# Readerless matmuls, reordered TensorE queues and row-half pairs in an eight-layer sequence kernel

## Chip, cores and metric

The kernel runs on one core of one Trainium2 chip, in float32 throughout. The metric is the device time of one execution in microseconds; the kernel before was run three times. Beside those runs one execution was profiled, and every time inside the kernel below comes from that one.

## What is computed

The input is `x` of 8 sequences x 256 tokens x 128 channels (2048 tokens, one of 16 tiles of 128 tokens at a time). Eight layers follow, and each one ends in `x = layernorm(x + layer(x))` over the 128 channels:

```python
x = _layernorm(x + _L0_attn_ref(x, ...))   # 0: linear attention, 16 heads, softmax of q and of k
x = _layernorm(x + _L0_ffn_ref(x, ...))    # 1: gelu(x @ w1 + b1) @ w2 + b2, 512 hidden
x = _layernorm(x + _L1_attn_ref(x, ...))   # 2: q (k^T v) with 16 heads of 64, no softmax
x = _layernorm(x + _L1_ffn_ref(x, ...))    # 3: mixture of experts
x = _layernorm(x + _L2_attn_ref(x, ...))   # 4: long convolution by a Fourier transform
x = _layernorm(x + _L2_ffn_ref(x, ...))    # 5: ternary weights, quantised activations
x = _layernorm(x + _L3_attn_ref(x, ...))   # 6: state-space layer (SSD)
x = _layernorm(x + _L3_ffn_ref(x, ...))    # 7: token mixing, sigmoid(r) * (relu(k)^2 @ Wv)
```

The parts that the change touches, cut to their core:

```python
# 3: 8 experts, 448 hidden units = 3 blocks of 128 and a tail of 64, 80 slots for each expert and sequence
router_logits = x @ gate_w.T
...                                        # softmax, top 2, position of each token in its expert's 80 slots
h1 = jnp.einsum('ebcm,emh->ebch', dispatch, w1)
h3 = jnp.einsum('ebcm,emh->ebch', dispatch, w3)
expert_out = jnp.einsum('ebch,ehm->ebcm', jax.nn.silu(h1) * h3, w2)
# 5
gamma = jnp.max(jnp.abs(xn))               # over all tokens and channels
xq = jnp.clip(xn * QB / gamma, -QB + EPS, QB - EPS)
# 6
zxbcdt = u @ W_in.T                        # z, x|B|C, dt (4 columns)
dt = jax.nn.softplus(zxbcdt[..., D_INNER + CONV_DIM:] + dt_bias)
xc = lax.conv_general_dilated(...)         # causal, 4 taps for each channel
...                                        # chunks, decays, states, gate, rms norm, out projection
```

## The kernel before

The 16 tiles are worked in four chunks of four tiles (`NC` = 4, a chunk is 512 tokens and one PSUM bank of 512 columns). Each engine has its own program, written out by hand in the order in which it runs; semaphores carry every dependence, and there is no planner. So a step that is not ready holds up all that stands behind it on its engine.

A layer goes so: `x_transpose(level, c)` (L1534) turns the four tiles of chunk c by four transposes into PSUM bank c; ScalarE copies them to `xT` (`xT_out`, L743); TensorE multiplies; the result lands in PSUM; VectorE adds it to `x_tok` and takes the statistics (`ln_stats`, L1114 to L1119; for layer 7 L1111 and L1112); GpSimd makes reciprocal deviations (`ln_rstd`, L565 to L568); VectorE (L1124) or ScalarE (L748) normalises. Nearly every float32 matmul is two instructions of TensorE, a transpose is one.

Names that the steps below use:

- `keep_clock(n)` (L1724 to L1726) is n matmuls of 512 columns into PSUM bank 6 that nothing reads. Before, it stands at four places: 2 after layer 2's last product, 3 and 1 around the router's mask, 2 after layer 5.
- Layer 1: `hidden0(c)` (L1642) transposes chunk c, waits for its copy and makes the hidden units; `out0(c)` (L1649) is the second product. The order is hidden0(0), hidden0(1), out0(0), hidden0(2), out0(1), hidden0(3), out0(2), out0(3). Then 16 matmuls of 64 rows (L1664) make layer 2's `l1B`: eight on rows 0 to 63, then eight on rows 64 to 127, banks 4 to 7 in turn, and ScalarE copies each bank (L799).
- Router: `x_transpose(3, c)` and `router(c - 1)` (L1743, four matmuls of 8 columns) take turns; then two transposes of the convolution kernel (L1756, L1757), `router(3)`, `keep_clock(3)`. VectorE makes the mask in a chain of small operations (L1237 to L1255), TensorE counts positions (L1762 to L1764), then VectorE builds the dispatch matrices.
- Experts: TensorE does for each expert eight units (hidden block by half of the slots, 320 columns; L1827 for w1, L1830 for w3), and after the first two units of the next expert `expert_out` (L1802): for each half of the slots four blocks of hidden units, the last of them the tail of 64, padded by zeros to 128 rows. The zeros are written by GpSimd (L627, L632).
- Layer 4: `u_in(c)` (L1865) projects; VectorE adds the bias (`u_out`, L1304); `transform(hb)` (L1877) is two pairs of matmuls of 512 columns; VectorE multiplies spectra (L1314), GpSimd adds them (L661), TensorE turns them back. On GpSimd `add_bias(4, c)` (L559) stands right behind layer 3's reciprocal deviations.
- Layer 5: transposes of `xh` (L1534), then a maximum over everything: VectorE's L1332 and L1368, a transpose (L1918), VectorE again, a matmul (L1920).
- Layer 6: `project_x` (L1941), `conv_bc` (L1953), `project_dt` (L1959, 16 matmuls of 4 columns), `project_z` (L1971); VectorE's convolution `taps(c, k)` is one operation L1391 and three L1393. Then the loop over p = 2b + half for the eight sequences b: `first_state` (L2013), `decays` (L2007), `scores` (L1995), the products (L2088) behind VectorE's L1468, `state_y` (L2018), `y_transpose` (L2027), for b = 3, 5, 7 `out3` (L2040). VectorE does taps(3, 0) and taps(3, 1) in this loop, whole, at b = 1 and b = 2. GpSimd's large operations there are L678 and L713.
- Layer 7: `key` (L2106, L2107), `receptance` (L2115, L2117), `value` (L2125).

## Time and profile before

| what | value |
|---|---|
| three runs, median (lowest to highest) | 531.16 us (528.29 to 531.96) |
| the profiled execution: its own time | 534.42 us |
| its span in the profile | 532.7 us |
| busy in that span: TensorE, VectorE, ScalarE, GpSimd | 461.2, 324.6, 217.7, 208.1 us |
| granted TensorE clock, mean over the span | 0.94 of 2.4 GHz |

The profile divides the span into instructions by engine, with the source line, and gives what ended the idle time ahead of each. The chain of waits is followed back from the last instruction. The granted clock has two levels here, 1.0 (2.4 GHz) and 0.5 (1.2 GHz); a stretch between the two holds some of each.

### The profile page before, as it was taken

What the parts mean: (1) busy time and instruction counts of PE and PEld (TensorE: products, weight loads), DVE (VectorE), ACT (ScalarE), POOL (GpSimd) and SP (SyncE); (2) the same over time, 40 slices, a digit from 0 to 9 for tenths busy, and PEclk for the clock granted to TensorE, in tenths of its full rate; (3) what the DMA queues carried; (4) which work ended last, traced back from release to release, by engine and by line L of the source; (5) the groups of instructions that cost most, each with busy time, mean ns of one, the idle gap of its engine ahead of it and who ended that gap; (6) DMA issues with size and microseconds to landing.
All of it is one profiled execution on the core that took longest, in us unless ns stands there. A gap on an engine that the chain in (4) does not pass through costs nothing.

```text
span 532.7 us, 7313 instructions
## 1 busy us (share of the span) xinstructions
PE 461.2 (87%) x2501; PEld 336.1 (63%) x2501; DVE 324.6 (61%) x866; ACT 217.7 (41%) x433; POOL 208.1 (39%) x276
## 2 busy tenths in 40 slices
PE   3878999999978799999999999687279997999892
PEld 2547578667766576666666699356156655676772
DVE  1687765199564794333332216687596969767584
ACT  1234632695350256333333222005534862473434
POOL 3596696100050797000000013586340325665534
PEclk9999899999986999999999999889578998899897
DMA  5930000300000000212121000000000000000002
GB/s 135 254 74 1 1 0 2 105 2 2 1 0 0 0 2 1 52 52 53 52 53 52 2 1 0 2 0 2 0 0 2 0 0 1 2 0 2 1 1 79
DMA packets 23020, 13.17 MB, mean 25 GB/s; under 512 B 5820, under 2 KB 22600, under 8 KB 22984
## 3 DMA queue, kind: packets, MB, share of 16 engines
q1 hardware_dynamic: 22984, 12.71, 9.0%
q8 instruction: 20, 0.33, 0.3%
q14 instruction: 16, 0.13, 0.1%
HBM read 11.66 MB, written 1.05 MB: 24 GB/s over the span
## 4 chain that ended last, share of the span: by engine, by line
PE 65%; DVE 16%; POOL 6%; ACT 5%; issue 4%; DMA 1%; SPq 1%; POOLq 0%; ACTq 0%; DVEq 0%
PE ps L1802 7%; PE ps L1827 6%; PE ps L1830 5%; DVE arena_b L1393 3%; PE ps L1855 3%; PE ps L1642 3%; PE ps L1684 3%; PE ps L1649 3%; PE ps L2007 3%; PE ps L1702 2%; PE ps L1692 2%; PE ps L2088 2%; PE ps L1778 2%; PE ps L1877 2%; PE ps L1534 2%
## 5 line engine op out<-in xcount | busy, mean ns | idle before, releaser
L565 POOL TENSOR_SCALAR nmr<-mv 128x4 f32<-128x4 f32 x32 | 7.6, 239 | 209.9 <-DVE mv L1119 208.8
L1295 DVE TENSOR_TENSOR arena_a<-ps,arena_b 128x320 f32<-128x320 f32 (+1 forms) x64 | 31.4, 492 | 65.1 <-PE ps L1830 55.5
L891 ACT ACTIVATE arena_b<-ps 128x320 f32<-128x320 f32 (+1 forms) x64 | 27.7, 435 | 59.9 <-PE ps L1827 59.9
L1827 PE MATMUL ps<-arena_b,arena_a 128*128 128x320 f32 x128 | 45.5, 437 | 2.0 <-DVE arena_a L1295 1.0
L1124 DVE TENSOR_SCALAR x_tok<-x_tok,mv,rstd 128x128 f32<-128x128 f32 x78 | 34.8, 507 | 18.5 <-POOL nmr L568 17.7
L1114 DVE TENSOR_TENSOR x_tok<-ps,x_tok 128x512 f32<-128x512 f32 x20 | 13.6, 679 | 40.7 <-PE ps L1855 20.1
L1802 PE MATMUL ps<-arena_a 128*128 128x320 f32 x128 | 35.9, 433 | 0.6 <-DVE arena_a L1295 0.6
L567 POOL TENSOR_TENSOR rstd<-rstd,mhalf 128x4 f32<-128x4 f32 x32 | 34.6, 1080 | 2.7
L636 POOL TENSOR_TENSOR arena_a<-arena_a 128x640 f32<-128x640 f32 x16 | 27.4, 1747 | 18.6 <-DVE arena_a L1268 15.1
L1830 PE MATMUL ps<-arena_b,arena_a 128*128 128x320 f32 x96 | 33.7, 432 | 0.0
L1219 DVE SCALAR_TENSOR_TENSOR arena_a<-arena_a 128x128 f32<-128x128 f32 x126 | 33.2, 346 | 0.0
L1827 PEld LDWEIGHTS ps<-arena_b,arena_a 128*128 128x128 f32 x128 | 23.5, 190 | 14.3 <-issue 4.3
L1802 PEld LDWEIGHTS ps<-arena_a 128*128 128x128 f32 x128 | 24.2, 190 | 11.1 <-DVE arena_a L1295 1.1
L748 ACT ACTIVATE x_tok<-x_tok,nmr,rstd 128x128 f32<-128x128 f32 x50 | 20.7, 482 | 24.9 <-POOL nmr L568 24.9
L743 ACT ACTIVATE xT<-ps 128x512 f32<-128x512 f32 x24 | 14.0, 594 | 36.0 <-PE ps L1534 36.0
L1393 DVE SCALAR_TENSOR_TENSOR arena_b<-arena_a,cols,arena_b 128x510 f32<-128x510 f32 (+2 forms) x27 | 28.1, 1041 | 0.9
L1116 DVE BATCH_NORM_STATS2 bn<-x_tok 128x6 f32<-128x128 f32 x128 | 27.9, 281 | 1.1
L1534 PE MATMUL ps<-ident,x_tok 128*128 128x128 f32 x112 | 20.7, 320 | 9.0 <-ACT x_tok L748 4.0
L1534 PEld LDWEIGHTS ps<-ident,x_tok 128*128 128x128 f32 x112 | 16.3, 171 | 16.2 <-issue 5.9
L678 POOL TENSOR_TENSOR arena_a<-tri,arena_b 128x1024 f32<-128x1024 f32 x8 | 17.9, 2236 | 14.5 <-DVE arena_b L1412 14.5
L1268 DVE TENSOR_TENSOR arena_a<-iota_slot,arena_a 128x640 f32<-128x640 f32 x16 | 23.5, 1510 | 0.0
L1830 PEld LDWEIGHTS ps<-arena_b,arena_a 128*128 128x128 f32 x96 | 18.2, 190 | 7.6
(290 smaller groups left out, 1081.0 us busy)
## 6 DMA issues: line engine op xcount, KB each, us to landing
arena_a<-in_L_ffn_w SPq DMA_DIRECT2D x16, 192.0 KB, 3.1
arena_a<-in_L_ffn_w SPq DMA_DIRECT2D x8, 224.0 KB, 2.3
x_tok<-in_L_attn_x SPq DMA_DIRECT2D x4, 256.0 KB, 8.1
out<-x_tok SPq DMA_DIRECT2D x4, 256.0 KB, 2.3
arena_a<-in_L_ffn_w SPq DMA_DIRECT2D x2, 256.0 KB, 6.6
arena_a<-in_L_attn_W_q SPq DMA_DIRECT2D x1, 512.0 KB, 5.4
arena_a<-in_L_attn_W_k SPq DMA_DIRECT2D x1, 512.0 KB, 6.6
arena_a<-in_L_attn_W_v SPq DMA_DIRECT2D x1, 512.0 KB, 6.4
```

What stands on the lines that cost most here:

```text
L567: link(g.tensor_tensor(scale[:, t], scale[:, t], mhalf[:, t], ALU.pow))
L636: g.tensor_tensor(comb[:, t % 4].rearrange("p (e s) -> p e s", s=CAP), disp[:, t % 4], r_pr[:, t, :].unsqueeze(2).broadcast_to([P, EXPERTS ...
L891: a.activation(esil[dst, n % 2, :], ps[src, 4 + n % 2, 0:HALF_SLOTS], ACT.Silu).then_inc(s_sil, 1)
L1116: ins = v.bn_stats(bn[:, i, :], x_tok[:, i, :])
L1124: ins = v.tensor_scalar(dst[:, i, :], x_tok[:, i, :], stats[:, i, 0:1], scale[:, i:i + 1], ALU.subtract, ALU.mult)
L1219: ins = v.scalar_tensor_tensor(out=kT[:, i], in0=kexp[:, q, :], scalar=kW[:, i, q:q + 1], in1=kT[:, i], op0=ALU.mult, op1=ALU.add)
L1295: v.tensor_tensor(eh[r, e % 2, j, HALF_SLOTS * hb:HALF_SLOTS * (hb + 1)], ps[r, (6 if full else 4) + m % 2, 0:HALF_SLOTS], esil[r, m % 2, ...
L1393: ins = v.scalar_tensor_tensor(out=acc[:, :, j:SEQ], in0=src[:, :, 0:SEQ - j], scalar=cols[:, 9 + 4 * k - j:10 + 4 * k - j], in1=acc[:, :, ...
L1534: mm = te.transpose(ps[:, c, P * i:P * (i + 1)], src[:, CT * c + i, :], ident[:])
L1802: mm = te.matmul(ps[:, 2 * (e % 2) + hb, 0:HALF_SLOTS], ew2[e % 2][:, j, :], eh[:, e % 2, j, HALF_SLOTS * hb:HALF_SLOTS * (hb + 1)], start ...
L1827: te.matmul(ps[:, 4 + n % 2, 0:HALF_SLOTS], ew13[e % 2][:, P * j:P * (j + 1)], rhs, start=True, stop=True).then_inc(s_eh1, 1)
L1830: te.matmul(ps[:, 6 + n % 2, 0:HALF_SLOTS], ew13[e % 2][:, P * (NFB + j):P * (NFB + j + 1)], rhs, start=True, stop=True).then_inc(s_eh3, 1)
```

## The change

1. `keep_clock` gets more calls and a choice of bank: one after each of the first three transposes of the router (3), 6 for 3 and 3 for 1 around the mask; in layer 4 one after u_in(1), one after u_in(2), two after u_in(3); in layer 5 none, one, two and three after its four transposes and one behind the transpose of the maximum; in layer 6 one ahead of project_x(0) and one ahead of the last products of the loop.
2. The router's products come after its transposes as far as they may: T0, T1, R0, T2, T3, R1, R2, R3, and the two kernel transposes after them.
3. Layer 1: the transposes of chunk c + 1 stand ahead of out0(c - 1). The `l1B` matmuls alternate between rows 0 to 63 and rows 64 to 127, and ScalarE copies in the order in which the banks fill.
4. Experts: for one half of the slots the tail's hidden units lie on rows 64 to 127, for the other on rows 0 to 63, without zeros; w1's and w2's tail are loaded twice (7 DMAs for each expert, was 5). `expert_out` does the six full products first and then the two tails of 64 rows one behind the other. GpSimd's four memsets and the wait for them go.
5. GpSimd waits at two places until the normalisation before is complete, ahead of its large operations of layer 1 and ahead of add_bias(4, c).
6. Layer 6: project_dt is cut in four, one piece behind each of four blocks of project_x; the eight operations of taps(3, k) go one to each p from 0 to 7 (`tap3`).
7. Layer 7: value(2) stands ahead of receptance(3).

```diff
@@ experts' weights
-                                 (ew13[e % 2][:, EXP_HID + TAIL:2 * EXP_HID], I["L1_ffn_w3"][e][:, 0:FULL]),
+                                 (ew13[e % 2][:, EXP_HID + TAIL:W13 - FULL], I["L1_ffn_w1"][e][:, FULL:EXP_HID]),
+                                 (ew13[e % 2][:, W13 - FULL:W13], I["L1_ffn_w3"][e][:, 0:FULL]),
...
+                                 (ew2[e % 2][0:TAIL, NFB - 1, :], w2[FULL:EXP_HID, :]),
@@ GpSimd
                 add_bias(1, c, 1)
+                if c == 0:
+                    pool.wait_ge(s_xtok, normalised(0, NC - 1))
...
-            for r in range(2):
-                g.memset(ew2[r][0:P - TAIL, NFB - 1, :], 0.0).then_inc(s_zero, 1)
...
             pool.wait_ge(s_four, 48)
+            pool.wait_ge(s_xtok, normalised(3, NC - 1))
             for c in range(NC):
                 add_bias(4, c, 2)
@@ VectorE
+            def tap3(step):
+                k, j = divmod(step, 4)
...
+                if j == 0:
+                    dve.wait_ge(s_raw, 8 + k)
+                    ins = v.tensor_scalar(acc, src, cols[:, 9 + 4 * k:10 + 4 * k], cols[:, 3 + k:4 + k], ALU.mult, ALU.add)
+                else:
+                    ins = v.scalar_tensor_tensor(out=acc[:, :, j:SEQ], in0=src[:, :, 0:SEQ - j],
+                                                 scalar=cols[:, 9 + 4 * k - j:10 + 4 * k - j],
+                                                 in1=acc[:, :, j:SEQ], op0=ALU.mult, op1=ALU.add)
...
-                    if b in (1, 2):
-                        taps(3, b - 1)
...
+                if p < 8:
+                    tap3(p)
@@ TensorE, layer 1
             for c in range(NC + 1):
                 if c < NC:
                     hidden0(c)
+                if c + 1 < NC:
+                    x_transpose(1, c + 1)
                 if c >= 1:
                     out0(c - 1)
...
+            for k in range(2):
                 for i in range(4):
+                    pair = 4 * k + i
+                    for half in range(2):
+                        r = half_rows(2 * half)
+                        mm = te.matmul(ps[:, 4 + k + 2 * half, P * i:P * (i + 1)], l1w[r, 2, pair, :],
+                                       wT[r, WO1 + P * pair:WO1 + P * (pair + 1)], start=True, stop=True)
@@ router
-            for c in range(NC):
-                x_transpose(3, c)
-                if c:
-                    router(c - 1)
+            x_transpose(3, 0)
+            keep_clock(1)
+            x_transpose(3, 1)
+            keep_clock(1)
+            router(0)
+            x_transpose(3, 2)
+            keep_clock(1)
+            x_transpose(3, 3)
+            router(1)
+            router(2)
+            router(3)
...
-            router(NC - 1)
-            keep_clock(3)
+            keep_clock(6)
             pe.wait_ge(s_mask, 1)
...
-            keep_clock(1)
+            keep_clock(3)
             pe.wait_ge(s_pos, 1)
@@ expert_out
                 for hb in range(2):
-                    for j in range(NFB):
-                        mm = te.matmul(ps[:, 2 * (e % 2) + hb, 0:HALF_SLOTS], ew2[e % 2][:, j, :],
-                                       eh[:, e % 2, j, HALF_SLOTS * hb:HALF_SLOTS * (hb + 1)],
-                                       start=(j == 0), stop=(j == NFB - 1))
-                    mm.then_inc(s_eop, 1)
+                    for j in range(NFB - 1):
+                        te.matmul(ps[:, 2 * (e % 2) + hb, 0:HALF_SLOTS], ew2[e % 2][:, j, :],
+                                  eh[:, e % 2, j, HALF_SLOTS * hb:HALF_SLOTS * (hb + 1)],
+                                  start=(j == 0), stop=False)
+                for hb in range(2):
+                    r = tail_rows(1 - hb)
+                    te.matmul(ps[:, 2 * (e % 2) + hb, 0:HALF_SLOTS], ew2[e % 2][r, NFB - 1, :],
+                              eh[r, e % 2, NFB - 1, HALF_SLOTS * hb:HALF_SLOTS * (hb + 1)],
+                              start=False, stop=True).then_inc(s_eop, 1)
@@ layers 4 to 7
             u_in(1)
+            keep_clock(1)
             x_transpose(4, 2)
             u_in(2)
+            keep_clock(1)
             x_transpose(4, 3)
             transform(0)
             u_in(3)
+            keep_clock(2, 0)
             transform(1)
...
             for c in range(NC):
                 x_transpose(5, c)
+                keep_clock(c, 7)
             pe.wait_ge(s_gmx, 1)
             te.transpose(ps[0:1, 4, 0:P], cols[:, 29:30], ident[:]).then_inc(s_gt, 1)
+            keep_clock(1, 7)
...
             x_transpose(6, 0)
-            project_x(0)
+            keep_clock(1)
+            project_x(0, (0, 1))
...
-            project_x(1)
-            project_dt()
-            project_x(2)
+            project_x(1, (0,))
+            project_dt(0)
+            project_x(1, (1,))
+            project_dt(1)
+            project_x(2, (0,))
+            project_dt(2)
+            project_x(2, (1,))
+            project_dt(3)
+            project_x(2, (2,))
...
+                if p == 2 * BATCH - 1:
+                    keep_clock(1, 4)
...
             key(3)
+            value(2)
             receptance(3)
-            value(2)
             value(3)
```

## Rows read from the trace of the kernel before

**Rows 1.** The page: granted clock in 40 slices of the span; the chain by engine.
```profile
PEclk9999899999986999999999999889578998899897
...
PE 65%; DVE 16%; POOL 6%; ACT 5%; issue 4%; DMA 1%; SPq 1%; POOLq 0%; ACTq 0%; DVEq 0%
```

**Rows 2.** Busy time by stretch (from:to, length, engines' busy time and count, PEclk, DMA).
```profile
155.20:168.90 13.70, 13.03 (x51) 10.97 (x52) 3.97 (x18) 5.48 (x14) 2.82 (x8) 0.50 0.00 0
...
339.05:344.50 5.45, 5.42 (x10) 2.40 (x11) 2.60 (x3) 0.12 (x1) 0.84 (x1) 0.69 0.01 3
348.50:353.90 5.40, 5.39 (x10) 2.19 (x11) 4.98 (x5) 0.00 (x0) 5.04 (x3) 0.68 0.00 0
...
397.20:400.70 3.50, 3.47 (x5) 1.39 (x6) 2.38 (x13) 2.11 (x5) 2.62 (x6) 0.55 0.00 0
```

**Rows 3.** Instructions in order of time (start, length in us): fillers, at either clock.
```profile
150.59 1.88 PE L1724 MATMUL ps<-wT,ident 128*128 128x512 f32 x4
...
165.28 4.61 PE L1724 MATMUL ps<-wT,ident 128*128 128x512 f32 x6
```

**Rows 4.** Instructions in order of time, router and mask.
```profile
158.21 0.87 ACT L748 ACTIVATE x_tok<-x_tok,nmr,rstd 128x128 f32<-128x128 f32 x2
...
165.46 0.29 DVE L1237 TENSOR_REDUCE arena_a<-ps 128x16 f32<-128x128 f32 x1 [6.69 <-PE ps L1743]
...
171.30 0.43 PE L1762 MATMUL ps<-arena_a,tri 128*128 128x64 f32 x2 [1.42 <-DVE arena_a L1255]
```

**Rows 5.** The chain of waits in order of time (start, length), layer 1.
```profile
66.88 3.57 PE ps L1649 x32
71.57 3.70 PE ps L1642 x8
```

**Rows 6.** The chain of waits: head products, expert_out.
```profile
109.35 1.90 PE ps L1702 x32
...
216.98 4.31 PE ps L1802 x16
```

**Rows 7.** Busy time by stretch of line L1664 alone (matmuls, weight loads).
```profile
92.07:92.63 0.56, 0.56 (x11) 0.56 (x9) 1.00 0.00 0
91.50:92.07 0.57, 0.57 (x7) 0.57 (x6) 1.00 0.00 0
```

**Rows 8.** Instructions in order of time, layer 3's end and layer 4.
```profile
331.68 1.11 DVE L1124 TENSOR_SCALAR x_tok<-x_tok,mv,rstd 128x128 f32<-128x128 f32 x4
...
333.78 3.71 POOL L559 TENSOR_TENSOR x_tok<-x_tok,bias_tok 128x512 f32<-128x512 f32 x3
333.87 3.96 DVE L1124 TENSOR_SCALAR x_tok<-x_tok,mv,rstd 128x128 f32<-128x128 f32 x4 [1.07 <-POOL nmr L568]
...
346.02 4.61 DVE L1314 TENSOR_TENSOR arena_a<-ps,arena_b 128x1024 f32<-128x1024 f32 x4
```

**Rows 9.** Instructions in order of time, layer 5.
```profile
380.67 2.13 PE L1534 MATMUL ps<-ident,arena_a 128*128 128x128 f32 x8 [7.08 <-ACT arena_a L748]
...
384.58 0.37 PE L1918 MATMUL ps<-ident,cols 128*1 128x128 f32 x1 [1.78 <-DVE cols L1368]
```

**Rows 10.** Instructions in order of time, layer 6 up to its loop.
```profile
410.86 0.22 DVE L1405 TENSOR_TENSOR arena_b<-ps,arena_b 128x64 f32<-128x64 f32 x1 [3.50 <-PE ps L1959]
```

**Rows 11.** Instructions in order of time, layer 6's loop.
```profile
440.80 0.65 PE L2013 MATMUL ps<-arena_a 128*64 128x256 f32 x2
...
442.32 4.74 DVE L1393 SCALAR_TENSOR_TENSOR arena_b<-arena_a,cols,arena_b 128x510 f32<-128x510 f32 x3
...
460.24 0.65 PE L2013 MATMUL ps<-arena_a 128*64 128x256 f32 x2
...
468.80 0.65 PE L2013 MATMUL ps<-arena_a 128*64 128x256 f32 x2
...
475.57 0.65 PE L2013 MATMUL ps<-arena_a 128*64 128x256 f32 x2
```

**Rows 12.** Instructions in order of time, layer 7's end.
```profile
521.66 0.69 DVE L1111 TENSOR_TENSOR arena_b<-ps,arena_b 128x512 f32<-128x512 f32 x1 [1.36 <-PE ps L2125]
```

More of the change, by code:

```diff
@@ L250, in build @@
         s_kf = sem("ssm_spectrum_ready")
-        RW = 2 * EXP_HID + NFB * P
-        ew13 = [carve(A, RW * r, 2 * EXP_HID) for r in range(2)]
-        ew2 = [carve(A, RW * r + 2 * EXP_HID, NFB, P) for r in range(2)]
-        disp = carve(A, 2816, 4, EXPERTS, CAP)
-        comb = carve(A, 5376, 4, EXPERTS * CAP)
-        eh = carve(A, 7936, 2, NFB, SLOTS)
+        W13 = 2 * EXP_HID + TAIL
+        RW = W13 + NFB * P
+        ew13 = [carve(A, RW * r, W13) for r in range(2)]
+        ew2 = [carve(A, RW * r + W13, NFB, P) for r in range(2)]
+        disp = carve(A, 2944, 4, EXPERTS, CAP)
+        comb = carve(A, 5504, 4, EXPERTS * CAP)
+        eh = carve(A, 8064, 2, NFB, SLOTS)
         eoT = carve(A, 13440, BATCH, EXPERTS, CAP)
@@ L623, in _ @@
                 ln_rstd(2, c)
-            for r in range(2):
-                g.memset(ew2[r][0:P - TAIL, NFB - 1, :], 0.0).then_inc(s_zero, 1)
             for t in range(NT):
-                if t == 4:
-                    pool.wait_ge(s_kps, 1)
-                    for r in range(2):
-                        g.memset(eh[0:P - TAIL, r, NFB - 1, :], 0.0).then_inc(s_zero, 1)
                 pool.wait_ge(s_disp, t + 1)
@@ L796, in _ @@
                                  bias=b1c[:, j:j + 1]).then_inc(s_g0, 1)
-            for k in range(4):
-                act.wait_ge(s_ab, 2 + k + 1)
+            for n, k in enumerate((0, 2, 1, 3)):
+                act.wait_ge(s_ab, 2 + n + 1)
                 a.activation(l1B[:, 4 * k:4 * k + 4, :], ps[:, 4 + k, :].rearrange("p (h c) -> p h c", c=P),
@@ L1398, in taps @@
                 ins.then_inc(s_conv, 1)
+            def tap3(step):
+                k, j = divmod(step, 4)
+                src = xraw[:, k, CHUNK * 3:].rearrange("p (b t) -> p b t", b=2)
+                acc = xc[:, k, CHUNK * 3:].rearrange("p (b t) -> p b t", b=2)
+                if j == 0:
[5 more added lines that the diff above has]
+                                                 in1=acc[:, :, j:SEQ], op0=ALU.mult, op1=ALU.add)
+                if j < 3:
+                    link(ins)
+                else:
+                    ins.then_inc(s_conv, 1)
             taps(0, 0)
@@ L1659, in _ @@
             pe.wait_ge(s_g0, 16)
-            for k in range(4):
-                r = half_rows(k)
+            for k in range(2):
                 for i in range(4):
-                    pair = 4 * (k % 2) + i
-                    mm = te.matmul(ps[:, 4 + k, P * i:P * (i + 1)], l1w[r, 2, pair, :],
-                                   wT[r, WO1 + P * pair:WO1 + P * (pair + 1)], start=True, stop=True)
-                mm.then_inc(s_ab, 1)
+                    pair = 4 * k + i
[3 more added lines that the diff above has]
+                                       wT[r, WO1 + P * pair:WO1 + P * (pair + 1)], start=True, stop=True)
+                        if i == 3:
+                            mm.then_inc(s_ab, 1)
             for c in range(NC):
@@ L1720, in _, with keep_clock @@
                 mm.then_inc(s_out, 1)
-            def keep_clock(times):
+            def keep_clock(times, bank=6):
                 for _ in range(times):
-                    te.matmul(ps[:, 6, :], ident[:], wT[:, 0:BANK], start=True, stop=True)
+                    te.matmul(ps[:, bank, :], ident[:], wT[:, 0:BANK], start=True, stop=True)
             keep_clock(2)
@@ L1825, in _ @@
                     pe.wait_ge(s_xdv, BATCH)
[L1827 removed]
+                at = P * j if j < NFB - 1 else FULL + TAIL * hb
+                te.matmul(ps[:, 4 + n % 2, 0:HALF_SLOTS], ew13[e % 2][:, at:at + P], rhs,
                           start=True, stop=True).then_inc(s_eh1, 1)
                 if j < NFB - 1:
[L1830 removed]
+                    at = W13 - FULL + P * j
+                    te.matmul(ps[:, 6 + n % 2, 0:HALF_SLOTS], ew13[e % 2][:, at:at + P], rhs,
                               start=True, stop=True).then_inc(s_eh3, 1)
@@ L1929, in _, with project_x @@
             keep_clock(2)
-            def project_x(c):
+            def project_x(c, blocks):
                 pe.wait_ge(s_xT, 6 * NC + c + 1)
@@ L1937, in project_x @@
                     pe.wait_ge(s_raw, 2)
-                for k in range(3 if c == 2 else 2):
+                for k in blocks:
                     if c == 3:
@@ L1954, in conv_bc, with project_dt @@
                 mm.then_inc(s_bcp, 1)
-            def project_dt():
-                for t in range(NT):
-                    pe.wait_ge(s_xT, 6 * NC + t // CT + 1)
+            def project_dt(c):
+                pe.wait_ge(s_xT, 6 * NC + c + 1)
+                for t in range(CT * c, CT * (c + 1)):
                     mm = te.matmul(ps[:, 7, N_HEADS3 * t:N_HEADS3 * (t + 1)], xTt(t), wT[:, W3IN + 640:W3IN + 644],
                                    start=True, stop=True)
-                mm.then_inc(s_dtp, 1)
+                if c == NC - 1:
+                    mm.then_inc(s_dtp, 1)
             def project_z(c):
@@ L2065, in _ @@
             project_z(3)
-            project_x(3)
+            project_x(3, (0, 1))
             conv_bc(3)
```

15 lines of the change are left out of this document (6 added, 9 removed).

## The prediction, on record before the result

> **What bounds the kernel now.** I read the page first, for the clock and the chain by engine [rows 1]: TensorE has 65% of the chain, VectorE 16%. So most of the 532.7 us span is a queue of TensorE, and what it loses there (a lower clock, a wait in program order) is lost to the end. Then busy time by stretch [rows 2]: 155.2 to 168.9 runs wholly at 1.2 GHz; 339 to 344.5, 348.5 to 353.9 and 397.2 to 400.7 in large part, with TensorE busy all through. Then the chain in order of time and the instructions around each edit, to see which wait ends last. Three kinds of loss stand out: matmuls at half speed, VectorE operations that last as long as a GpSimd operation beside them [rows 8, 11], and steps stuck behind others in a queue.
>
> **Price of a filler.** Two `keep_clock` matmuls took 1.88 us at 2.4 GHz from the first start to the last modelled end, six half matmuls 4.61 us at 1.2 to 2.4 [rows 3]: 0.85 us each at 2.4, so 1.7 at 1.2. The change adds 21. A filler costs nothing where TensorE would have idled as long, and its whole length where ready work stands behind it.
>
> **Part by part, in order of time.**
>
> *Layer 1, transposes ahead.* out0 ends at 66.88 + 3.57 = 70.45, the next hidden0 starts at 71.57 [rows 5]: 1.12 us, in which four transposes stream 4 x 0.11 (an instruction of 128 columns is 3.57/32 = 0.11) and the rest waits for ScalarE's copy. Now out0 hides the copy for chunks 2 and 3: 2 x 0.68 = **-1.4**. GpSimd's new wait there frees VectorE earlier; nobody late needs that.
>
> *l1B by row halves.* In 92.07 to 92.63, where the program passes from rows 0 to 63 to rows 64 to 127, 11 instructions run against 7 in the equal stretch before [rows 7]: the two halves of the array run side by side. So 16 matmuls (32 instructions, 3.5 us) take half, -1.7; but ScalarE's four bank copies are then late next, one behind the other. Bounds 0 and -1.7; I take **-0.7**.
>
> *Router.* At 1.2 GHz all of it is TensorE's, and the logits are complete at 165.46 [rows 4]. In the new order T0 at 153.9 is followed by a filler, so the idle time that let the clock fall at 155.2 is half filled, and I expect 2.4 GHz. ScalarE ends the last normalisation at 159.08 [rows 4]; T3 ends at 159.7, R1 to R3 are 3 x 8 instructions of 0.11, the logits come at 162.5: **-2.9**. The fillers between are covered by the normalisation, except 0.2. VectorE's mask chain lasts 171.30 - 165.46 = 5.8 us; six fillers at 2.4 GHz are 5.1 and fit, but at 1.2 GHz they would stand 4.4 in front of the counts. Three for one behind the counts delay the first gather by 0.3, which has slack ahead of VectorE's four dispatch matrices.
>
> *Experts.* expert_out is 16 instructions in 4.31 us, 0.27 each [rows 6]. The tail is 4 of them. In the head products, 32 instructions that alternate between two column halves take 1.90 us, where 16 slots of 0.107 are 1.71 [rows 6]: two at a time, with 0.19 for both changes of mode. If row halves do the same, the tails take 2 slots: -0.54 + 0.19 = -0.35 for each of 8 experts; the last one gives 0.2 back, since its first copy no longer overlaps: **-2.6**. Bounds: one slot of the four saved instead of two gives -0.5; no overlap at all costs 8 x 0.19 = +1.5. The two more DMAs for each expert are issued by SyncE, which has nothing else then, and the expert's weights are due some 8 us after; GpSimd's memsets were idle time. Zero.
> Here a rule speaks against my value. The Trainium skill ("TensorE: Matmul & The Clock Gate", Part 3, "The mechanism") says that matmuls start and end in program order; with two passes of the first tail ahead of the second's, only three slots could come of it. By that rule the term would be -0.5. The 1.90 us in [rows 6] speaks against it for column halves.
>
> *Layer 4.* VectorE's last normalisation of layer 3 took 3.96 us beside GpSimd's three add_bias, 1.11 when alone [rows 8]. GpSimd's wait puts it first: -2.8, of which the two fillers in front of T3 take 0.7 (one fits in idle time): transform(0) starts at 337.0 for 339.08. It then takes 4 x 0.85 = 3.4 us for 5.4 [rows 2]. The products follow (1.15 each [rows 8]), from 338.9 for 342.5; the sixth, which releases transform(1)'s second half, ends at 346.8, and transform(1) at 348.5 for 353.9 [rows 2]. VectorE's second six end 4.2 earlier, too. **-5.2**, bounds -4.2 and -5.4.
> The Trainium skill ("SBUF — State Buffer", "SBUF: two separate sides") has a rule for this: one port pair is held by VectorE or GpSimd for a whole instruction. The trace agrees: 3.96 for 1.11.
>
> *Layer 5.* The clock is low here, as 7 us of idle time end at 380.67, and the two chunks of transposes take 2.13 us [rows 9]. Two fillers now stand between them, though the second chunk is ready 1 us after the first: +3.4 at 1.2 GHz, about 2.8 if the clock rises midway. Then three more stand in front of the transpose of the maximum: 2.6 at 2.4 GHz, of which ScalarE's and VectorE's steps cover about 2; one more behind it delays the next matmul by 0.3. VectorE, which does the quantising and statistics after, gains nothing from the clock. **+3.6**, bounds 0.5 and +6.
>
> *Layer 6, head.* The filler ahead of project_x(0) fits into a copy's wait; that product takes 1.7 for 3.5 [rows 2], and conv_bc starts 1.4 earlier (then VectorE's normalisation is late next). dt is complete after four blocks of project_x for two: +1.7. So VectorE, which idles 3.5 us for dt [rows 10] and is the bound to the loop, gets it 0.4 later, while TensorE gains 3.1 (the low stretch after the 16 tiny matmuls goes too). First_state waits for a chain of both and ScalarE: bounds +0.4 and -3.1, I take **-1.4**.
>
> *Layer 6, loop.* From first_state(1) to first_state(3) 19.44 us pass; a sequence without out3 and taps takes 475.57 - 468.80 = 6.77 [rows 11]. The taps (three operations 4.74 us, beside GpSimd's) and a low clock cost 19.44 - 13.54 = 5.9. One operation for each p fits into VectorE's waits, two for each sequence being 1.5 us alone and 3.2 beside GpSimd. **-5.5**, bounds -2 and -6.
>
> *Layer 7.* VectorE waits 1.36 for value(2) [rows 12]; value(2) now stands ahead of 1.8 us of receptance. What is late next is square_k(3), which frees VectorE at 520.3. **-1.3**. The filler ahead of the loop's last products is covered by their wait.
>
> **Sum:** -1.4 - 0.7 - 2.9 - 2.6 - 5.2 + 3.6 - 1.4 - 5.5 - 1.3 = -17.4, against the profiled execution's 534.4: 517.0. That one lies 3.3 above the median of the three runs, partly by clock falls that the change takes away, so I count -16 from 531.2: **515**.
>
> **Rivals.**
> *A, the pairs and taps give little (519 to 521).* The tails take three slots (+2), and each tap waits for a GpSimd operation and holds up the next L1468 (+3.5: the loop gains 2). For it: the 1.6 us of each tap in [rows 11]. Against: 1.90 us in [rows 6], and VectorE's waits in the steady loop.
> *B, the fall isn't prevented (about 524).* The change doesn't do what it says: idle time ahead of T0 or the router's tiny products still bring 1.2 GHz. Then the router gains nothing (+2.9), transform(0) and (1) stay slow (+3.5), mask fillers reach over the mask (+2). For it: the clock was low from 155.2 on, ahead of most of the transposes [rows 2]. Against: half of that time now streams.
> *C, slower (537).* Where fillers share the low clock with ready work, each is 1.7 us. Router: three in front (+5.1), the six over the mask (+4.4), less the 1.2 that the order saves: +8.3 for -2.9. Layer 4: +2.5 for -5.2. Layer 6's head: +2.5 for -1.4. With -1.4 - 0.7 - 2.6 - 5.5 - 1.3 kept and layer 5's +3.6 this is +5.4 on 531.2. It decides if the clock is at 1.2 GHz in those three stretches together.
> *D, more (508 to 510).* Layer 5's fillers raise the clock early and hide (-3), and first_state follows TensorE (-1.7).
>
> **Chances.** Forecast, 511 to 518: 0.55. A: 0.18. B: 0.11. C: 0.04. D: 0.12. The range 507 to 523 holds the forecast, A and D and part of B. Within 1% (5.3 us, about what a measurement of this kernel tells from no change) is B's upper end: 0.06; slower 0.03; faster 0.91.
>
> **What would show it.** Right: clock 1.0 from the router to the first gather and through transform(0) and (1); L1124 of layer 3's last chunk at 1.1 us; expert_out near 4.0 us; first_state(1) to (3) near 14 us; a gap between the third and the last chunk of layer 5's transposes near 3 us. Wrong: expert_out at 4.3 or more, which makes row halves unlike column halves; TensorE idle behind L1468 in the loop; a low clock in the router. The term that I trust least is layer 5's, since its size hangs on when the clock rises.

## Result, and the profile after

The changed kernel takes 517.31 us (median of 4 runs, 516.98 to 517.37) against 531.56 (528.29 to 532.45), ratio 0.974 with a 95% interval of 0.970 to 0.978. The forecast was 515, its range 507 to 523. The profiled execution's span is 515.2 us, 17.5 below that of before.

The page, same two lines as [rows 1]: clock by slice, chain by engine. The low slices of the router, the transforms and layer 6 are gone; one low place is left, in layer 5, besides the last slice.

```profile
PEclk9999999999999999999999999998589999999998
...
PE 59%; DVE 15%; POOL 9%; issue 6%; ACT 6%; DMA 2%; SPq 1%; POOLq 0%; DVEq 0%; ACTq 0%
```

Busy time by stretch (from:to, length, busy time and count by engine, PEclk), for [rows 2]: router, transform(0), transform(1), layer 5, project_x(0).

```profile
150.00:158.30 8.30, 7.87 (x54) 6.03 (x53) 2.10 (x11) 5.61 (x14) 3.13 (x7) 1.00 0.00 0
328.80:332.40 3.60, 3.60 (x12) 1.69 (x10) 1.61 (x2) 0.60 (x1) 2.98 (x3) 1.00 0.00 0
336.40:340.70 4.30, 3.99 (x10) 1.76 (x11) 4.30 (x4) 0.00 (x0) 4.28 (x2) 1.00 0.00 0
357.70:371.60 13.90, 7.76 (x18) 3.80 (x19) 8.35 (x41) 8.80 (x19) 6.89 (x17) 0.51 0.00 0
...
387.50:389.60 2.10, 2.10 (x8) 1.07 (x8) 1.33 (x10) 2.04 (x6) 1.79 (x5) 1.00 0.00 0
```

Where the time went is read by matching one instruction at each stage's end in both traces and taking how far it has moved; the difference of two such shifts belongs to the stage between them. Against the terms of the prediction:

| stage, up to | shift, us | of the stage | forecast |
|---|---|---|---|
| layer 0 (unchanged), first hidden0 | -1.79 | -1.8 | 0 |
| layer 1, last out0 | -3.69 | -1.9 | -1.4 |
| l1B, layer 2's last product | -4.56 | -0.9 | -0.7 |
| router, mask's counts | -7.44 | -2.9 | -2.9 |
| experts, first out transpose | -8.31 | -0.9 | -2.6 |
| layer 4, last Wout | -13.25 | -4.9 | -5.2 |
| layer 5, project_x(0) | -9.70 | +3.6 | +3.6 |
| layer 6's head, first_state(0) | -10.98 | -1.3 | -1.4 |
| layer 6's loop, last out3 | -15.98 | -5.0 | -5.5 |
| layer 7, last normalisation | -17.43 | -1.5 | -1.3 |

Instructions in order of time (start, length), one after the other: layer 1's hidden0 and out0 [rows 5], the fillers behind the router [rows 3] and the counts behind the mask [rows 4].

```profile
61.39 3.70 PE L1660 MATMUL ps<-xT,arena_a 128*128 128x512 f32 x8 [0.83 <-ACT xT L745]
64.92 0.60 PE L1554 MATMUL ps<-ident,x_tok 128*128 128x128 f32 x4
65.36 3.74 PE L1667 MATMUL ps<-arena_a 128*128 128x128 f32 x32
68.94 3.60 PE L1660 MATMUL ps<-xT,arena_a 128*128 128x512 f32 x8
...
155.25 2.74 PE L1765 MATMUL ps<-wT,xT 128*128 128x8 f32 x24
...
158.10 5.32 PE L1746 MATMUL ps<-wT,ident 128*128 128x512 f32 x12
163.87 0.43 PE L1789 MATMUL ps<-arena_a,tri 128*128 128x64 f32 x2 [0.45 <-DVE arena_a L1258]
```

From one hidden0 to the next it was 8.39 us (71.57 - 63.18), and is now 7.55 (68.94 - 61.39). The six fillers end 0.45 before the mask; they fit at 2.4 GHz, as forecast.

The same view for the end of layer 3 [rows 8], the wait for dt [rows 10], first_state(1) and (3) [rows 11]: the normalisation takes 1.12 us for 3.96, the loop's two sequences 14.24 us (444.06 - 429.82) for 19.44. For [rows 12]: value(2)'s sums are taken at 506.89 with no wait ahead.

```profile
325.57 1.12 DVE L1127 TENSOR_SCALAR x_tok<-x_tok,mv,rstd 128x128 f32<-128x128 f32 x4 [1.07 <-POOL nmr L574]
...
401.67 0.22 DVE L1425 TENSOR_TENSOR arena_b<-ps,arena_b 128x64 f32<-128x64 f32 x1 [3.94 <-PE ps L1996]
...
429.82 0.65 PE L2051 MATMUL ps<-arena_a 128*64 128x256 f32 x2
444.06 0.65 PE L2051 MATMUL ps<-arena_a 128*64 128x256 f32 x2
...
506.89 0.66 DVE L1114 TENSOR_TENSOR arena_b<-ps,arena_b 128x512 f32<-128x512 f32 x1
```

So the total agrees, but three things call for a test: the experts gave a third of what was forecast; the 21 fillers, waits and orders act on the same stretches, so that a stage's sum doesn't say which of them paid; and layer 5 lost 3.6 us that need not be lost.

### The profile page after: what moved, and what is told of

The parts are those of the page before. It is cut to its first block, busy times and chain, and to the rows that moved or that the text cites. A ratio compares the mean times of both kernels' runs of the same rounds, so it can differ in the third digit from the quotient of the medians.

```text
span 515.2 us, 7412 instructions
## 1 busy us (share of the span) xinstructions
PE 458.3 (89%) x2543; PEld 325.1 (63%) x2543; DVE 314.0 (61%) x866; ACT 216.8 (42%) x433; POOL 209.3 (41%) x272
## 3 DMA queue, kind: packets, MB, share of 16 engines
HBM read 12.18 MB, written 1.05 MB: 26 GB/s over the span
## 4 chain that ended last, share of the span: by engine, by line
PE 59%; DVE 15%; POOL 9%; issue 6%; ACT 6%; DMA 2%; SPq 1%; POOLq 0%; DVEq 0%; ACTq 0%
PE ps L1858 6%; PE ps L1828 5%; PE ps L1862 4%; PE ps L1887 4%; PE ps L1706 3%; DVE arena_b L1396 3%; PE ps L1667 3%; PE ps L1660 3%; PE ps L1724 3%; PE ps L1714 3%; PE ps L1805 2%; PE ps L1554 2%; POOL rstd L573 2%; PE ps L1746 2%; ACT x_tok L750 2%
## 5 line engine op out<-in xcount | busy, mean ns | idle before, releaser
L1127 DVE TENSOR_SCALAR x_tok<-x_tok,mv,rstd 128x128 f32<-128x128 f32 x78 | 25.3, 386 | 18.7 <-POOL nmr L574 17.8
L1746 PE MATMUL ps<-wT,ident 128*128 128x512 f32 x58 | 30.2, 643 | 0.0
L1828 PE MATMUL ps<-arena_a 128*128 128x320 f32 x96 | 27.2, 433 | 0.6 <-DVE arena_a L1298 0.6
L1554 PEld LDWEIGHTS ps<-ident,x_tok 128*128 128x128 f32 x112 | 14.3, 151 | 14.8 <-issue 7.0
L1828 PEld LDWEIGHTS ps<-arena_a 128*128 128x128 f32 x96 | 18.2, 190 | 8.5 <-DVE arena_a L1298 1.1
L1554 PE MATMUL ps<-ident,x_tok 128*128 128x128 f32 x112 | 18.2, 290 | 5.1 <-ACT x_tok L750 2.9
```

What stands on the lines that cost most here:

```text
L1554: mm = te.transpose(ps[:, c, P * i:P * (i + 1)], src[:, CT * c + i, :], ident[:])
L1746: te.matmul(ps[:, bank, :], ident[:], wT[:, 0:BANK], start=True, stop=True)
L1828: te.matmul(ps[:, 2 * (e % 2) + hb, 0:HALF_SLOTS], ew2[e % 2][:, j, :], eh[:, e % 2, j, HALF_SLOTS * hb:HALF_SLOTS * (hb + 1)], start=(j = ...
```

## Experiments

All kernels are the changed one with one edit or one group of edits taken back or moved (e11 starts from e9). They were timed in three groups, each beside the kernel before, whose medians were 531.49, 531.19 and 530.35 us. The table gives, by the same matching of instructions, how much longer (+) each stage of the experiment is than in the changed kernel. Each row comes from one profiled execution. Where nothing was edited and the clock didn't fall, the stages behind layer 0 agree within 0.3 us, those of layer 5 within 0.5.

| run | layer 0 | 1 | l1B | router | experts | 4 | 5 | 6 head | 6 loop | 7 | median (range), us |
|---|---|---|---|---|---|---|---|---|---|---|---|
| e12 padded | -0.3 | 0 | 0 | 0 | **+0.9** | 0 | -0.3 | 0 | 0 | 0 | 517.2 (one) |
| e5 same rows | -1.3 | 0 | 0 | 0 | **+3.8** | 0 | -0.5 | 0 | 0 | 0 | 519.3 (518.0 to 522.3) |
| e3 no new fillers | -0.1 | 0 | 0 | **+2.6** | -0.1 | **+0.2** | **-3.5** | **0** | **+0.5** | 0 | 516.4 (515.3 to 519.3) |
| e9 router's only | -2.0 | 0 | 0 | 0 | 0 | **-0.7** | **-3.5** | **0** | **+1.5** | 0 | 513.5 (512.2 to 516.0) |
| e2 layer 5 bare | -0.5 | 0 | 0 | 0 | -0.1 | 0 | **-3.5** | 0 | +1.5 | 0 | 513.5 (511.6 to 514.6) |
| e8 moved fillers | **+0.5** | 0 | 0 | 0 | -0.1 | 0 | **-3.5** | 0 | 0 | **0** | 513.0 (511.4 to 514.1) |
| e4 dt in one | +1.4 | 0 | 0 | 0 | -0.1 | 0 | +0.1 | **+1.7** | +1.7 | 0 | 520.9 (518.3 to 521.9) |
| e11 dt sooner | -1.1 | 0 | 0 | +1.1 | -0.1 | **-0.7** | **-3.5** | **-0.8** | **0** | 0 | 511.9 (511.6 to 517.8) |
| e6 no GpSimd wait | +0.7 | 0 | 0 | 0 | +0.3 | **+3.8** | +0.1 | 0 | 0 | 0 | 520.6 (518.1 to 521.9) |
| e7 taps whole | +0.3 | 0 | 0 | 0 | -0.1 | 0 | -0.3 | 0 | **+5.3**, +1.7 | 0 | 523.7 (522.3 to 524.9) |
| e10 orders undone | -0.8 | **+1.9** | **+0.9** | **+0.1** | -0.1 | 0 | +0.5 | 0 | +1.5 | **+1.5** | 521.8 (520.8 to 526.1) |

What was edited is bold; the rest is what differs between any two executions. Layer 0 varies with the arrival of the first loads and with a fall of the clock at 52 us, which came in e4 and in the profiled execution of before; the 1.5 to 1.7 us in the loop column are a fall at 478 to 491 us, between layers 6 and 7. e3, e9 and e11 lack the filler ahead of the loop's last products, and all three have a fall there (477.6, 478.6 and 474.1 us, for 0.5, 1.5 and 0 us). With that filler e2, e4, e7 and e10 have one too, but the changed kernel, e5, e6, e8 and e12 have none. So what that filler is worth isn't settled. The medians hold both kinds of chance, so the stages are the sharper reading here.

### Tails of the experts

Undone (e1, and e12 for the profile; padded tails, five DMAs, memsets back):

```diff
-                    for j in range(NFB - 1): ... stop=False)
-                for hb in range(2): te.matmul(..., ew2[e % 2][r, NFB - 1, :], eh[r, ...], stop=True)
+                    for j in range(NFB):
+                        mm = te.matmul(..., ew2[e % 2][:, j, :], eh[:, e % 2, j, ...], stop=(j == NFB - 1))
```

> The changed kernel with the experts' tails as in the kernel before: padded by zeros to 128 rows, five DMAs for each expert, each half of the slots with its four blocks in a row; all else as changed. Forecast as it stands on record (pairs on different rows save 0.35 us for each expert): +2.6 us on the changed kernel's 517.3, so 519.9, and expert_out at 4.31 us against 3.96. Theory M, formed from the trace after (the two tails do run side by side, but each of the two changes between 64-row and 128-row matmuls costs 0.2 us, not 0.1): +0.9 us, so 518.2. Theory N (pairs bring nothing; the 0.9 us seen came from elsewhere, the DMAs or the missing memsets): 517.3, within 0.3.

> The kernel with padded tails once more, for its profile: the first one's profiled execution had every matmul about five times as long. Theory M: 12.22 us from one expert_out to the next as in the kernel before, against 12.08 in the changed kernel and 12.61 with 64-row tails on the same rows; the stage of the experts 0.9 us longer than in the changed kernel. Rival N: 12.08.

Measured: three runs of e1 at 517.65 to 521.52; its profiled execution, which is left out of these, took 2619.88 us (last section). e12: 517.15.

Changes of mode without the pair (e5):

```diff
-                    r = tail_rows(1 - hb)
+                    r = tail_rows(1)
```

> The changed kernel with both tails of 64 rows on rows 64 to 127, no zeros, order of expert_out unchanged: the changes of mode stay, the side-by-side running goes. Theory M (two slots of 0.27 us saved for each expert by the pair, 0.4 us paid for two changes of mode): +0.54 x 8 = +4.3 us on 517.3, so 521.6, and from the first of expert_out's instructions to the first behind it 4.7 us against 4.06 in the changed kernel and 4.30 in the kernel before. Rival (the tails take three slots and the changes are cheap, as the rule on program order has it): +2.2, so 519.5. Rival (64-row matmuls are no slower and no faster in a pair; the cost lies in the change alone): 517.3.

Measured: 519.31, the stage +3.80. Instructions in order of time around one expert_out, first of the changed kernel:

```profile
209.41 3.39 PE L1828 MATMUL ps<-arena_a 128*128 128x320 f32 x12
212.73 0.81 PE L1833 MATMUL ps<-arena_a 64*128 64x320 f32 x4
213.47 0.81 PE L1858 MATMUL ps<-arena_b,arena_a 128*128 128x320 f32 x2
214.11 0.70 PE L1862 MATMUL ps<-arena_b,arena_a 128*128 128x320 f32 x2
```

then of e5, both tails on the same rows:

```profile
208.09 3.39 PE L1828 MATMUL ps<-arena_a 128*128 128x320 f32 x12
211.42 1.34 PE L1833 MATMUL ps<-arena_a 64*128 64x320 f32 x4
212.69 0.81 PE L1858 MATMUL ps<-arena_b,arena_a 128*128 128x320 f32 x2
213.33 0.70 PE L1862 MATMUL ps<-arena_b,arena_a 128*128 128x320 f32 x2
```

and of e12, padded:

```profile
209.09 4.47 PE L1834 MATMUL ps<-arena_a 128*128 128x320 f32 x16
213.40 0.70 PE L1860 MATMUL ps<-arena_b,arena_a 128*128 128x320 f32 x2
```

The first 0.04 us of the tails' line alone, busy time by stretch, in the changed kernel and then in e5: two instructions have started on different rows, one on the same rows.

```profile
212.72:212.76 0.04, 0.03 (x2) 0.03 (x2) 1.00 0.00 0
...
211.40:211.44 0.04, 0.02 (x1) 0.02 (x1) 1.00 0.00 0
```

On different rows the four instructions take 0.74 us (213.47 - 212.73), on the same rows 1.27 (212.69 - 211.42): 0.53 less, which is two slots of 0.27. So the pair runs side by side whole, as forecast, and not in three slots of 0.27 (0.81 us and more), as rival A had it. What eats the gain is the change of mode. Twelve full instructions are 12 x 0.27 = 3.23, but the tail starts 3.32 after them: 0.09. The pair is 0.74 for 0.54: 0.20. The next full one starts its successor 0.64 after itself where two slots are 0.54: 0.10. Together 0.39 for each expert, 0.2 for each of the two changes. From one expert_out to the next it is 12.22 us padded, 12.61 on the same rows, 12.08 in the pair, the same in the first six intervals of each trace but for one of 12.18 in the changed kernel.

### Fillers

All 21 gone (e3):

```diff
-            keep_clock(1)      # three times, router
-            keep_clock(6)
+            keep_clock(3)
-            keep_clock(3)
+            keep_clock(1)
-            keep_clock(1)      # layer 4, twice
-            keep_clock(2, 0)
-                keep_clock(c, 7)
-            keep_clock(1, 7)
-            keep_clock(1)      # layer 6, ahead of project_x(0)
-                    keep_clock(1, 4)
```

> The changed kernel without any of the 21 new readerless matmuls (the five of before stay: 2 after layer 2, 3 and 1 around the mask, 2 after layer 5); orders, waits, pairs, taps and dt as changed. Forecast, term by term on the changed kernel's 517.3: router at 1.2 GHz again with only its new order, +1.7; layer 4 with both transforms at 1.2 GHz, less 0.7 for the fillers ahead of T3, +3.3; layer 5 -3.5; layer 6's head, project_x(0) at 1.2 GHz, +1.0: 519.8. Rival B (the readerless matmuls change no clock, they only cost): -3.5 in layer 5, -0.7 in layer 4, -0.3 in layer 6: 512.8, with the clock in the router and the transforms as in the changed kernel.

Measured: 516.40, 0.9 below the changed kernel: all of them together bring nothing. (The fillers of before that stay are eight, 2 + 3 + 1 + 2, and not five.) By stage: the router loses 2.6, layer 5 gains 3.5, layer 4 and layer 6's head are as they were within 0.2. Busy time by stretch in e3's router, ahead of the fall and behind it:

```profile
149.00:153.30 4.30, 2.21 (x17) 1.85 (x17) 2.10 (x13) 3.94 (x11) 3.62 (x9) 1.00 0.00 0
153.36:163.50 10.14, 9.96 (x38) 8.01 (x39) 2.90 (x11) 2.60 (x7) 0.16 (x1) 0.50 0.00 0
```

TensorE was busy 2.21 of 4.3 us, then the clock fell, and R1 to R3 took twice as long. Where three fillers stood in that place, the clock held in ten profiles. In e11, with the same eight fillers, it fell all the same, at 156.7 us, behind the small products R1 to R3, and the six fillers then reached up to the mask's counts:

```profile
157.34 6.68 PE L1746 MATMUL ps<-wT,ident 128*128 128x512 f32 x12
163.86 0.33 PE L1789 MATMUL ps<-arena_a,tri 128*128 128x64 f32 x2
```

The counts came 1.1 us later for it, the +1.1 of e11's router. So the fillers make the fall rarer there (without them it came in before and in e3), but don't rule it out.

Only layer 5's gone (e2; the diff is the two lines with bank 7), and only the router's kept (e9):

> The changed kernel without the seven new readerless matmuls of layer 5 (none, one, two, three behind the four transposes, one behind the transpose of the maximum). Forecast (each second one stands in front of a ready transpose): -3.6 us, so 513.7; the third and last chunk of transposes back to one stretch near 2.1 us. Rival (they keep the clock up for layer 5's products and layer 6's head, and what they cost there comes back without them): -3.6 in layer 5, +1.5 to +2 by a clock fall after it, so 515.5. Rival (fillers cost nothing because ScalarE and VectorE are late anyway): 517.3.

> The changed kernel keeping of the new readerless matmuls only those around the router and its mask; those of layers 4, 5 and 6 go. From the run without any new ones (router 2.6 us later, layer 4 0.2 us later, layer 5 3.5 us earlier, layer 6 the same) against the changed kernel: 517.3 + 0.2 - 3.5 = 514.0. Rival (layer 4's ones do hold the clock of the transforms once the router's phase is as in the changed kernel): +2 to +3, so 516.5, with transform(0) or (1) at 1.2 GHz and a length near 5.4 us. Rival (layer 6's one keeps project_x(0) at 2.4 GHz): +1.5, with that product at 3.5 us.

Measured: 513.50 and 513.53. Layer 5 of the changed kernel, then of e2, in order of time:

```profile
359.70 1.12 PE L1554 MATMUL ps<-ident,arena_a 128*128 128x128 f32 x4 [1.21 <-ACT arena_a L750]
360.61 1.91 PE L1746 MATMUL ps<-wT,ident 128*128 128x512 f32 x2
...
367.45 1.11 PE L1554 MATMUL ps<-ident,arena_a 128*128 128x128 f32 x4 [4.93 <-ACT arena_a L750]
...
368.36 3.54 PE L1746 MATMUL ps<-wT,ident 128*128 128x512 f32 x4
...
371.74 0.60 PE L1554 MATMUL ps<-ident,arena_a 128*128 128x128 f32 x4
```

```profile
366.74 2.13 PE L1554 MATMUL ps<-ident,arena_a 128*128 128x128 f32 x8 [7.08 <-ACT arena_a L750]
370.65 0.37 PE L1953 MATMUL ps<-ident,cols 128*1 128x128 f32 x1 [1.78 <-DVE cols L1371]
```

The last chunk's transposes start 4.3 us after the third's (371.74 - 367.45) with two fillers at 1.2 GHz between them, against 1.0 without: 3.3 us for these two. The three behind the last chunk and the one behind the maximum's transpose add 0.2 together. The 2.4 GHz that follows is worth nothing to a stretch in which VectorE is late.

In e9 both transforms ran at 2.4 GHz with no filler in layer 4, and layer 4 was 0.7 shorter than in the changed kernel: the 0.7 that the fillers stand in front of T3. In e3 a fall did come, for transform(1) alone (5.15 us for 4.15), and cost as much as the fillers. project_x(0) ran at 2.4 GHz in both.

Fillers where TensorE idles (e8):

```diff
-                keep_clock(c, 7)
-            keep_clock(1, 7)
+                if c == 1:
+                    keep_clock(3, 7)             # layer 5, for the seven
+                if s >= BATCH + 3:               # layer 0, 2 and 4 matmuls of 128 columns
...
+                    te.matmul(ps[:, 6, 0:P], ident[:], ident[:], ...)
             x_transpose(7, 0)
+            keep_clock(1, 4)
```

> Towards a version that beats both: the changed kernel with layer 5's seven readerless matmuls replaced by three, all behind the second transposes, in front of the idle time of 6.5 us; one more behind the first transposes of layer 7 (2.5 us idle); and in layer 0, ahead of the last two transposes of the attention output, two and four readerless matmuls of 128 columns (idle 0.5 and 1.2 us). Forecast: layer 5 -3.5 as without any, and up to -1.0 more if three at 1.2 GHz (5.1 us, which end ahead of the third chunk's transposes) bring the clock back for them; the falls at 52 us (1.3 us) and at 481 or 489 us (1.5 us) don't come: 511.5 to 512.5 with a narrow spread. Rival (three fillers leave the clock low): layer 5 -3.5 only, 513.5. Rival (they end after the third chunk is ready): layer 5 -2, 515.

Measured: 513.00, ratio 0.964 (0.961 to 0.968). Layer 5 is -3.5, as without any: the rival. They ran in the gap, in 4.61 us where three take 2.6 at 2.4 GHz and 5.1 at 1.2, so the clock rose on the way, but it had fallen again for the last chunk (1.11 us for four transposes):

```profile
360.99 4.61 PE L1749 MATMUL ps<-wT,ident 128*128 128x512 f32 x6
367.84 0.86 PE L1554 MATMUL ps<-ident,arena_a 128*128 128x128 f32 x4 [2.23 <-ACT arena_a L750]
368.86 1.11 PE L1554 MATMUL ps<-ident,arena_a 128*128 128x128 f32 x4 [0.16 <-ACT arena_a L750]
```

The falls at 52 and 480 us didn't come in this one profile; six runs spread over 2.7 us, so whether the fillers prevent them isn't settled.

### The pieces of dt

All four pieces in one (e4), and all of dt one block of project_x sooner (e11, on e9):

```diff
-            project_x(1, (0,)); project_dt(0); project_x(1, (1,)); project_dt(1); project_x(2, (0,)); project_dt(2) ...
+            project_x(1, (0, 1)); project_dt(0) ... project_dt(3); project_x(2, (0, 1, 2))              # e4
+            project_x(1, (0,)); project_dt(0); project_dt(1); project_x(1, (1,)); project_dt(2);
+            project_x(2, (0,)); project_dt(3); project_x(2, (1, 2))                                      # e11
```

> The changed kernel with project_dt whole behind project_x(1), as in the kernel before; the filler ahead of project_x(0) stays. Forecast (VectorE is the bound from dt to the loop, and the split gives it dt two blocks of project_x = 1.7 us later): dt complete 1.7 us earlier and first_state(0) 1.3 to 1.7 us earlier, so 515.8. Rival (without the blocks between them the 16 products of 4 columns let the clock fall, as at 411 us in the kernel before, and conv_bc and project_z at 1.2 GHz give it back): 517.3, with a stretch at 1.2 GHz behind the products. Rival (TensorE sets first_state): no change in the time, clock 1.0.

> The kernel with the router's readerless matmuls only, and the four pieces of project_dt spread over three blocks of project_x in place of four (two pieces behind the first block, one behind the second and one behind the third). If VectorE is the bound from dt to the loop and the clock holds, dt is complete and first_state(0) starts 0.86 us earlier than with the changed kernel's split: 513.1 against 514.0. Rival (two pieces of eight tiny instructions in a row are enough for a clock fall, as all four in a row were): +2 to +3, 516 to 517, with a stretch at 1.2 GHz behind them.

Measured: 520.89 and 511.92, ratio of e11 0.967 (0.962 to 0.973). Busy time by stretch of e4: project_x(1), the 32 tiny instructions, what follows:

```profile
393.70:397.20 3.50, 3.50 (x12) 1.72 (x11) 3.36 (x6) 0.79 (x2) 0.00 (x0) 1.00 0.00 0
397.20:400.50 3.30, 3.30 (x29) 3.02 (x27) 1.75 (x3) 2.29 (x3) 0.00 (x0) 1.00 0.00 0
400.60:407.30 6.70, 6.70 (x14) 3.60 (x14) 5.21 (x11) 2.96 (x6) 1.57 (x1) 0.50 0.00 0
```

TensorE is busy throughout, and the clock falls right behind the products of four columns. Counted from project_x(0), VectorE has dt 1.1 us sooner, yet first_state(0) comes 1.7 later. With two pieces in a row (e11) the clock holds, dt comes 0.86 sooner and so does first_state(0), -0.84: VectorE is the bound from dt on as long as the clock holds, and against dt in one piece the split is worth what the clock is worth.

### GpSimd's wait, taps, orders

```diff
-            pool.wait_ge(s_xtok, normalised(3, NC - 1))      # e6
-                if p < 8: tap3(p)                            # e7
+                    if b in (1, 2): taps(3, b - 1)
```

> The changed kernel without GpSimd's wait ahead of add_bias(4, c). Forecast (VectorE's last normalisation of layer 3 lasts as long as the add_bias beside it, and transform(0) waits for it): that normalisation at 4.0 us against 1.1, the products of layer 4 2.8 us later, 520.1; if TensorE idles long enough ahead of the last transposes the clock falls in the transforms too, 522 to 524. Rival (what counted in layer 4 was the clock; the normalisation is hidden): 517.3 within 0.5.

> The changed kernel with taps(3, 0) and taps(3, 1) whole, at b = 1 and b = 2 of layer 6's loop. Forecast: the loop's two sequences with taps longer by the 5 us that the split gained, 522.3, first_state(1) to first_state(3) near 19 us against 14. Rival (the gain came from the low clock of 448.8 to 455.6, which was a consequence of chance and not of the taps): +1 to +2, so 518.8, with the clock at 1.0 in the loop.

> The changed kernel with four orders as in the kernel before, each to be read by its own stage: layer 1's transposes behind out0 again (forecast +1.4 us, the trace after showed 1.9 including GpSimd's wait), l1B on rows 0 to 63 and then 64 to 127 (forecast +0.7, trace 0.9), the router's products behind each transpose and router(3) last, with its readerless matmuls kept (forecast +1.2), value(2) behind receptance(3) (forecast +1.3, trace 1.45). Together +4.6 to +5.5, so 522 to 522.8. Rival (the gain of the router lay in the clock alone, and of layer 1 in the clock fall at 53 us that the profiled execution of before had and the changed one had not): +2.5, so 519.8.

Measured: 520.55, 523.67, 521.79 us. e10 puts four orders back at once; the stages tell them apart. e6, VectorE's last normalisation of layer 3 and TensorE behind it:

```profile
326.64 3.97 DVE L1126 TENSOR_SCALAR x_tok<-x_tok,mv,rstd 128x128 f32<-128x128 f32 x4 [1.22 <-POOL nmr L574]
...
330.66 0.66 PE L1553 MATMUL ps<-ident,x_tok 128*128 128x128 f32 x4 [1.12 <-DVE x_tok L1126]
331.86 5.40 PE L1908 MATMUL ps<-arena_b 128*128 128x512 f32 x8 [0.54 <-DVE arena_b L1306]
```

It lasts 3.97 us for 1.12 again, and transform(0), with the two fillers ahead of it, is back at 1.2 GHz (5.40 us for 3.60). So transform(0)'s low clock came back together with the idle time, in spite of the fillers, and the +3.8 hold both the longer normalisation and the clock. e7: first_state(1) and (2) 11.3 us apart for 7.5, with the taps at 4.73 us and the clock low behind them:

```profile
429.70 0.65 PE L2051 MATMUL ps<-arena_a 128*64 128x256 f32 x2
441.01 1.12 PE L2051 MATMUL ps<-arena_a 128*64 128x256 f32 x2
...
441.45 4.73 DVE L1396 SCALAR_TENSOR_TENSOR arena_b<-arena_a,cols,arena_b 128x510 f32<-128x510 f32 x3
```

In e10, with the fillers kept, layer 1's order is worth 1.9, l1B 0.9, value(2) 1.5, and the router's order 0.1. e10 keeps GpSimd's wait in layer 1 and yet gives back the whole 1.9, so that wait is worth nothing there.

## Why the prediction came out right, and where it was not

The likeliest case held: 517.3 lies in its 511 to 518, and of nine changed stages eight came within 0.5 us of their terms. Of the 2.3 us between 515 and the result, 1.7 are that term. By the profiled executions alone the sum was -17.4 and the spans moved by 17.5; but of these 1.8 are layer 0, which nothing changed, so that this agreement is luck: the nine stages sum to -15.6. The medians moved by 14.25, 1.4 less than the stages, which is the size of the allowance from -17.4 to -16; what these 1.4 are made of wasn't measured.

- **Experts**, -2.6 forecast, -0.9 measured. The step that failed is the 0.19 us "for both changes of mode". I took it from the head products as 1.90 - 1.71, a span that begins and ends inside the mode, so that it holds neither the start nor the instruction behind. The 0.107 stands in no row either; 16 slots of 3.57/32 us, by [rows 5], leave 0.12. e5 and e12 give 0.39 for the two. With it: -0.54 + 0.39 = -0.15, times eight, plus the 0.2 of the last, is -1.0. The overlap itself stands, for row halves as for column halves; rival A's sum for the tails (+2 on -2.6) is near by chance, its reason (three slots) wrong. The Trainium skill ("TensorE: Matmul & The Clock Gate", Part 3, "The mechanism") has matmuls start and end in program order; this trace doesn't agree. On the same rows (e5) a tail's first and second instruction are followed by those of the other tail, on different rows both first ones start within 0.04 us, before either second one, and the four take 0.74 us.
- **Router**, -2.9, measured 2.9, but split wrongly: 1.2 were put to the order and 1.7 to the clock. The order alone is 0.1 (e10) to 0.3 (e3: 2.9 - 2.6), the fillers 2.6, or 2.6 - 1.1 = 1.5 where the clock falls behind R1 to R3 as in e11.
- **Layer 4**, -5.2, measured -4.9. The normalisation's -2.8 (3.97 for 1.12 in e6) and the 0.7 of the fillers (e9) are right. That the fillers bring the clock back isn't shown: without them and with the wait, both transforms ran at 2.4 GHz in e9 and e11 and one fell in e3. In before and in e6 transform(0)'s fall followed the idle time that the wait ends. Before had a second one, in transform(1), which e6 hadn't; why is open.
- **Layer 5**, +3.6, measured +3.6, the term I had trusted least: fillers that share the low clock with ready work. The size is partly luck: the first two cost 3.3 (2.8 forecast), since the clock didn't rise midway, and the other four 0.2 (0.9 forecast). The gap between the third and the last chunk, for which I had given 3 us, is 3.2 (371.74 - 368.56).
- **Layer 6's head**, -1.4, measured -1.3, by another way. The filler brings nothing (e9); the split of dt, which I priced as a loss of 1.7 on VectorE's path, is worth 1.7 against dt in one piece (e4), since it keeps the clock. Against before this isn't shown in full: before had two falls of 3.4 us in the head, at 397.6 in project_x(0) and at 411.2 behind dt, e4 one of 6.8 us, and e4's head is 0.4 longer than before's. How the -1.3 divides between project_x(0)'s clock and the split, and what ended the fall at 397.6, is open.
- **Loop**, -5.5, measured -5.0, and 5.3 with the taps put back. The taps and the low clock behind them come and go together in before, after and e7; how much each is worth wasn't separated.
- **Layer 1** gave 1.9 for 1.4: the idle time was counted from out0's modelled end, 70.45, but the transposes start at 70.29 already, so there was more of it; what the last 0.2 are stays open. **l1B** and **layer 7** were as reasoned, with ScalarE's four copies and square_k(3) late next.
- **Rival C**, fillers at 1.2 GHz in front of ready work, came true in layer 5, and for a moment in e11's router. **Rival B** is what e3 shows when the router's fillers go.

Taking layer 5's fillers out beats both kernels: e2 (ratio 0.965, 0.960 to 0.969) and e8 (0.964, 0.961 to 0.968) lie below the changed kernel's 0.970 to 0.978, each against runs of before beside it. e11 has the lowest median, 511.92, but its six runs reach to 517.83, so it isn't shown to be better than e2.

## What to carry to other kernels

A readerless matmul paid here only in the router, where it filled idle time of TensorE ahead of TensorE-bound work: ask what is ready behind it, at the low clock, and whether the idle time can be ended at its cause instead. Price a pair of half-array matmuls with the changes of mode on both sides, not from a run of such pairs. When several edits aim at one stretch, match instructions of two traces stage by stage: the sums agreed here while what they were put down to was wrong in the router, in layer 4, in layer 6's head and in part in layer 5.
